# Routers of the last three token tiles as f32 products on x, and load places that differ by kind of stage

**Profiler page.** One profiled execution on the slowest core, in us unless ns is written; L12 is line 12 of the kernel. 1 busy time (PEld: TensorE's weight loads), 2 busy tenths in 40 slices (PEclk: granted clock), 3 DMA queues, 4 the chain that ended last, 5 costly groups with the idle time before them and its releaser, 6 DMA issues.

```text
span 1034.1 us, 18697 instructions
## 1 busy us (share of the span) xinstructions
PE 1001.6 (97%) x7262; PEld 554.6 (54%) x7262; DVE 643.7 (62%) x1109; ACT 653.3 (63%) x739; POOL 644.7 (62%) x348
## 2 busy tenths in 40 slices
PE   9999999999999989999999999999999999988987
PEld 4555444444454555555555565555555565555553
DVE  6989939754315555555665565565664665666657
ACT  5776525342214687767678776768776677777664
POOL 4467678433000478766677966668875667788761
PEclk9999999999999999999999999999999999999999
DMA  9886574752312899999999999999999999999995
GB/s 334 258 306 216 197 234 131 165 104 48 72 55 95 176 235 234 204 222 188 216 189 208 226 235 188 212 196 212 200 233 204 194 201 184 175 204 188 196 164 161
DMA packets 528092, 198.06 MB, mean 192 GB/s; under 512 B 486644, under 2 KB 513972, under 8 KB 528004
## 3 DMA queue, kind: packets, MB, share of 16 engines
q1 hardware_dynamic: 509796, 175.52, 83.8%
q10 hardware_dynamic: 18208, 21.34, 7.4%
HBM read 59.24 MB, written 13.63 MB: 70 GB/s over the span
## 4 chain that ended last, share of the span: by engine, by line
PE 79%; DMA 6%; DVE 4%; POOL 4%; SPq 3%; ACT 2%; issue 2%; DVEq 0%; POOLq 0%; ACTq 0%
PE ps L574 34%; PE ps L832 13%; PE ps L790 11%; PE ps L855 10%; PE ps L857 5%; DMA region_o<-region_y 3%; PE ps L810 3%; POOL region_y L1824 2%; SPq L541 1%; ACT p L1310 1%; DVE p_max L1659 1%; PE ps L596 1%; POOL x_res L1824 1%; DMA region_q<-region_q 1%; DVE bn L1398 1%
## 5 line engine op out<-in xcount | busy, mean ns | idle before, releaser
L1824 POOL TENSOR_TENSOR region_y<-p,region_b 128x1536 f16<-128x1536 f32 x128 | 397.2, 3103 | 245.9 <-ACT region_b L1029 224.3
L1310 ACT ACTIVATE p<-ps,p_max 128x1536 f32<-128x1536 f32 x128 | 197.0, 1539 | 145.0 <-DVE p_max L1659 143.9
L1659 DVE TENSOR_REDUCE p_max<-ps 128x1 f32<-128x1536 f32 x128 | 224.6, 1755 | 71.7 <-PE ps L810 41.5
L855 PE MATMUL ps<-region_q,region_c 128*128 128x192 f16 x1536 | 209.1, 247 | 9.2 <-DMA region_o<-region_y 8.2
L1029 ACT ACTIVATE region_b<-p 128x1536 f16<-128x1536 f32 x128 | 189.7, 1482 | 27.6 <-DMA region_c<-region_b 18.4
L857 PE MATMUL ps<-region_q,region_o 128*128 128x96 f16 x1536 | 203.7, 207 | 0.0
L832 PE MATMUL ps<-region_q,region_c 128*128 128x512 f16 x768 | 187.9, 381 | 1.2 <-DMA region_q<-region_q 1.1
L855 PEld LDWEIGHTS ps<-region_q,region_c 128*128 128x128 f16 x1536 | 150.9, 98 | 32.4 <-issue 17.2
L857 PEld LDWEIGHTS ps<-region_q,region_o 128*128 128x128 f16 x1536 | 150.8, 98 | 11.5
L574 PE MATMUL ps<-region_w,region_q 128*128 128x512 f16 x576 | 136.7, 383 | 2.3 <-DMA region_q<-region_q 1.7
L790 PE MATMUL ps<-ln_t,region_w 128*128 128x512 f16 x576 | 131.8, 380 | 0.0
(11 more groups left out here) (163 smaller groups left out, 1210.1 us busy)
## 6 DMA issues: line engine op xcount, KB each, us to landing
stage<-ctx_in SPq DMA_DIRECT2D x16, 512.0 KB, 4.7
stage<-ctx_t_in SPq DMA_DIRECT2D x15, 512.0 KB, 8.7
stage<-wo_in ACTq DMA_DIRECT2D x16, 384.0 KB, 5.2
k_scratch<-region_o SPq DMA_DIRECT2D x12, 384.0 KB, 5.8
stage<-wq_in ACTq DMA_DIRECT2D x12, 384.0 KB, 4.0
x_res<-x_in SPq DMA_DIRECT2D x8, 512.0 KB, 8.9
stage<-ft_in SPq DMA_DIRECT2D x8, 512.0 KB, 5.4
stage<-wb_in SPq DMA_DIRECT2D x8, 512.0 KB, 5.1
```

What stands on the lines that cost most here:

```text
L855: nc.tensor.matmul(bank(6, VW), pt_hi[:, m % PT, i, :], v_head[:, b, i, :], start=i == 0, stop=False, skip_group_check=True)
L1310: nc.scalar.activation(p32[:, m % 2, :], rows, ACT.Exp, bias=p_max[:, m % 4:m % 4 + 1], accum_out=den[:, m % 4:m % 4 + 1]).then_inc(e32_ok, 1)
L1659: nc.vector.reduce_max(p_max[:, m % 4:m % 4 + 1], rows, axis=AX, negate=True).then_inc(max_ok, 1)
L1824: return nc.gpsimd.tensor_tensor(out, a, b, op)
```

**Starting point.**

- median of 3 runs: 1036.13 us (1035.32 to 1037.83)
- the profiled execution, its own time: 1035.88 us
- its span in the profile: 1034.1 us
- mean granted TensorE clock: 0.995 of full speed
- PE busy, of the span: 1001.6 us, 97%
- DVE, ACT, POOL busy: 62%, 63%, 62%
- chain that ended last, by engine: PE 79%, DMA 6%, DVE 4%, POOL 4%, SPq 3%, ACT 2%

**Reference program.**

```python
x = x + tanh(g_xattn[0]) * _L0_xattn_ref(_layernorm(x), ctx_4096, ...)
x = x + tanh(g_ffn[0]) * _L0_ffn_ref(_layernorm(x), ...)
x = x + tanh(g_xattn[1]) * _L1_xattn_ref(_layernorm(x), ctx_4096, Wq, Wk, Wv, Wo)
x = x + tanh(g_ffn[1]) * _L1_ffn_ref(_layernorm(x), router_weight, router_bias, expert_bias)

def _L1_xattn_ref(latents, context, Wq, Wk, Wv, Wo):
    hidden = concatenate([context, latents], axis=1)
    q, k, v = latents @ Wq.T, hidden @ Wk.T, hidden @ Wv.T
    attn = softmax(einsum('bkgqd,bksd->bkgqs', q, k) * scale)
    return einsum('bkgqs,bksd->bkgqd', attn, v).reshape(...) @ Wo.T

def _L1_ffn_ref(hidden_states, router_weight, router_bias, expert_bias):
    logits = einsum('th,eh->te', flat, router_weight) + router_bias
    scores = softmax(logits)
    topk_w, topk_idx = top_k(scores, 8)
    w_sum = topk_w.sum(-1, keepdims=True)
    w_dense = zeros((T, 64)).at[arange(T)[:, None], topk_idx].add(topk_w)
    return flat * w_sum + w_dense @ expert_bias
```

**Modification.** Tiles 5, 6 and 7 no longer have their normalised rows formed for the router. The router's logits are linear in the normalised row: `rstd * (x . w) - mean * rstd * sum(w) + bias`. TensorE turns x itself in f32 (`x_turn`, two halves of four blocks per tile), ScalarE copies the halves from PSUM to SBUF (`take_x`), eight f32 products with the f32 router weights follow (`router32`, the weights loaded again into SBUF that the last stage doesn't use), and DVE scales and adds (`logits32`). The column sums of the router's weights are made once, by 16 small products in the last unit (`router_sums`). The order behind the loop is rewritten on TensorE, ScalarE and DVE; the turning of the second to last heads' tile moves into the last unit; the choice of experts for tiles 4 and 5 is finished on GpSimd as for the tiles before; the second product of a mixture takes 128 rows for 64. The tables of loads of keys, values and Wo now differ between the first stage, even and odd ones.

```diff
+        xt32 = (view(region_q, 7168, D, F32), view(region_q, 0, D, F32))
+        rw32 = view(region_q, 2048, NC * NE, F32)
...
-        eb_lo = region_b[0:NE, 3 * D // 2:2 * D].bitcast(F16)
+        eb_lo = region_b[:, 3 * D // 2:2 * D].bitcast(F16)
...
-        WQ_LOAD, WO_LOAD = {8: 0, 9: 1, 10: 2, 12: 3}, {3: 0, 4: 1, 5: 2, 6: 3}
-        K_LOAD = {0: (0,), 1: (1,), 2: (2,), 4: (3, 6), 6: (4, 7), 7: (5, 8)}
-        V_LOAD = {11: 0, 13: 1, 14: 2}
+        WQ_LOAD, WO_LOAD, WO_LOAD_FIRST = {8: 0, 9: 1, 10: 2, 12: 3}, {4: 0, 5: 1, 6: 2, 12: 3}, {0: 0, 1: 1, 2: 2, 4: 3}
+        K_LOAD_FIRST = {5: (0,), 6: (1,), 8: (2,), 9: (3, 6), 10: (4, 7), 12: (5, 8)}
+        K_LOAD_EVEN = {0: (0,), 1: (1,), 2: (2,), 4: (3, 6), 5: (4, 7), 6: (5, 8)}
+        K_LOAD_ODD = {0: (0,), 1: (1,), 2: (2,), 8: (3, 6), 9: (4, 7), 10: (5, 8)}
+        V_LOAD, V_LOAD_FIRST = {11: 0, 13: 1, 14: 2}, {13: 0, 14: 1, 15: 2}
...
+                if m == LAST + 4:
+                    sp.wait_ge(sc_ready, LAST)
+                    sp.dma_start(rw32, rw_d).then_inc(rw_ld, 16)
...
-            turn4(5)
-            store(2)
-            turn4(6)
-            for i in range(3, NT - 1):
+            for i in range(2, NT - 1):
...
+            def router_sums(at):
+                for c in range(NC):
+                    for h in range(2):
+                        nc.tensor.matmul(bank(at)[:, NJ * P:NJ * P + NE], ones_h[:, :], rw[:, c, h * NE:(h + 1) * NE],
+                                         start=c == 0 and h == 0, stop=c == NC - 1 and h == 1)
+
+            def x_turn(at, i, half):
+                pe.wait_ge(wo_free, 8 * (TS - 2) + 2 * i + half + 1)
+                for c in range(NC // 2):
+                    ins = nc.tensor.transpose(bank(at)[:, c * P:(c + 1) * P],
+                                              x_tile(i, (half * NC // 2 + c) * P, P), ident[:, :])
+                ins.then_inc(xt_ready, 1)
+
+            def router32(at, i):
+                pe.wait_ge(xt_ok, 2 * (i - 4))
+                for c in range(NC):
+                    ins = nc.tensor.matmul(bank(at, NE), xt32[i % 2][:, c * P:(c + 1) * P],
+                                           rw32[:, c * NE:(c + 1) * NE], start=c == 0, stop=c == NC - 1)
+                ins.then_inc(lg_ready, 1)
...
+                if m == NU - 1:
+                    pe.wait_ge(e32_ok, NU - 1)
+                    router_sums(0)
+                    pe.wait_ge(o_ok, NU - 4)
+                    turn_last(0, 30, (0, 1, 2))
...
-            pe.wait_ge(e32_ok, NU - 1)
-            pe.wait_ge(o_ok, NU - 4)
-            turn_last(0, 30, (0, 1, 2))
-            pe.wait_ge(fin_ok, 5)
-            pe.wait_ge(wo_free, 60)
-            expert_mix(7, 2, 1)
-            weigh(NU - 3)
             pe.wait_ge(lt_lo, 1)
             out_last(1, 30, 0, (0, 1, 2))
-            out_last(2, 30, 1, (0, 1))
+            weigh(NU - 3)
+            pe.wait_ge(e32_ok, NU)
+            x_turn(3, 5, 0)
+            x_turn(4, 5, 1)
+            out_last(2, 30, 1, (0, 1, 2))
+            pe.wait_ge(rw_ld, 16)
+            router32(5, 5)
+            pe.wait_ge(fin_ok, 5)
+            expert_mix(7, 2, 1)
             weigh(NU - 2)
-            out_last(2, 30, 1, (2,))
-            pe.wait_ge(e32_ok, NU)
-            expert_mix(5, 3, 0)
+            x_turn(3, 6, 0)
+            x_turn(4, 6, 1)
             pe.wait_ge(o_ok, NU - 1)
-            turn_last(4, 31, (0, 1))
+            turn_last(1, 31, (0, 1))
             weigh(NU - 1)
+            router32(2, 6)
             pe.wait_ge(lt_lo, 2)
-            out_last(0, 31, 0, (0, 1))
+            out_last(3, 31, 0, (0, 1))
+            out_last(4, 31, 1, (0, 1))
             pe.wait_ge(o_ok, NU)
-            turn_last(4, 31, (2,))
-            out_last(3, 31, 1, (0, 1))
+            turn_last(1, 31, (2,))
+            pe.wait_ge(fin_ok, 6)
+            expert_mix(7, 3, 0)
+            expert_mix(0, 3, 1)
             pe.wait_ge(lt_lo, 3)
-            out_last(0, 31, 0, (2,))
-            out_last(3, 31, 1, (2,))
+            out_last(3, 31, 0, (2,))
+            out_last(4, 31, 1, (2,))
+            pe.wait_ge(lg_step, 6)
+            expert_turn(5, 4)
+            x_turn(3, 7, 0)
+            x_turn(4, 7, 1)
+            expert_mix(6, 4, 0)
+            router32(1, 7)
             pe.wait_ge(fin_ok, 7)
-            expert_turn(5, 4)
-            pe.wait_ge(fin_ok, 6)
-            expert_mix(7, 3, 1)
-            pe.wait_ge(wx_ok, 5)
-            router(5, 5)
-            pe.wait_ge(wo_free, 64)
+            expert_mix(7, 4, 1)
+            expert_turn(5, 5)
+            keep_busy(4)
+            pe.wait_ge(fin_ok, 8)
+            expert_mix(0, 5, 0)
+            pe.wait_ge(lg_step, 7)
+            expert_mix(2, 5, 1)
             keep_busy(6)
-            pe.wait_ge(fin_ok, 8)
-            expert_mix(7, 4, 0)
-            expert_mix(6, 4, 1)
-            for half in range(2):
-                pe.wait_ge(wo_free, 63 - half)
-                pe.wait_ge(y7_ok, half + 1)
-                for c in range(half * NC // 2, (half + 1) * NC // 2):
-                    ins = nc.tensor.transpose(bank(half)[:, c % 4 * P:(c % 4 + 1) * P],
-                                              y4_buf[:, 1, c * P:(c + 1) * P], ident[:, :])
-                ins.then_inc(t7_ready, 1)
-            expert_turn(4, 5)
-            keep_busy(3)
-            pe.wait_ge(lg_step, 6)
-            router(5, 6)
-            keep_busy(2)
-            pe.wait_ge(wo_free, 63)
-            pe.wait_ge(t7_lo, 2)
-            router_last(2, 7)
+            pe.wait_ge(wx_ok, 6)
+            expert_turn(5, 6)
+            pe.wait_ge(lg_step, 8)
+            expert_turn(1, 7)
             pe.wait_ge(fin_ok, 9)
-            expert_mix(7, 5, 0)
+            expert_mix(6, 6, 0)
             pe.wait_ge(fin_ok, 10)
-            expert_mix(6, 5, 1)
-            keep_busy(9)
-            pe.wait_ge(wx_ok, 6)
-            expert_turn(4, 6)
-            pe.wait_ge(wo_free, 64)
-            expert_turn(3, 7)
+            expert_mix(7, 6, 1)
             pe.wait_ge(fin_ok, 11)
-            expert_mix(7, 6, 0)
-            expert_mix(0, 6, 1)
-            expert_mix(1, 7, 0)
+            expert_mix(0, 7, 0)
             pe.wait_ge(fin_ok, 12)
-            expert_mix(6, 7, 1)
+            expert_mix(2, 7, 1)
...
+                    take_last(1, 0, 30, slice(0, 3))
...
-                for piece in K_LOAD.get(u, ()):
+                for piece in (K_LOAD_FIRST if t == 0 else K_LOAD_ODD if t % 2 else K_LOAD_EVEN).get(u, ()):
...
-            take_last(1, 0, 30, slice(0, 3))
-            expert_norm(5)
-            take_last(2, 4, 31, slice(0, 2))
-            take_last(3, 4, 31, slice(2, 3))
-            expert_norm(6)
+            def take_x(at, i, half):
+                n = 2 * (i - 5) + half + 1
+                act.wait_ge(xt_ready, n)
+                if i == 7:
+                    act.wait_ge(lg_ready, 6)
+                copy(xt32[i % 2][:, half * 512:(half + 1) * 512], bank(at)).then_inc(xt_ok, 1)
+
+            act.wait_ge(pv_ok, LAST)
+            act.wait_ge(sc_ready, LAST)
+            take_x(3, 5, 0)
+            take_x(4, 5, 1)
+            expert_exp(5)
+            take_x(3, 6, 0)
+            take_x(4, 6, 1)
+            take_last(2, 1, 31, slice(0, 2))
+            take_last(3, 1, 31, slice(2, 3))
+            expert_exp(6)
             expert_weights(5, 4)
+            take_x(3, 7, 0)
+            take_x(4, 7, 1)
             expert_scale(4)
-            expert_exp(5)
-            act.wait_ge(ln_ok, LN4 + 8)
-            act.wait_ge(y4_lo, 6)
-            for half in range(2):
-                hs = slice(half * 512, (half + 1) * 512)
-                affine(y4_buf[:, 1, hs], x_tile(7, half * 512, 512), cols(rstd, LN4 + 7, 1), cols(nmr, LN4 + 7, 1)
-                       ).then_inc(y7_ok, 1)
-            for half in range(2):
-                act.wait_ge(t7_ready, half + 1)
-                copy(slab(7, HI)[:, half * 512:(half + 1) * 512], bank(half)).then_inc(t7_hi, 1)
-            expert_weights(4, 5)
+            expert_exp(7)
+            expert_weights(5, 5)
             expert_scale(5)
-            expert_exp(6)
-            expert_exp(7)
-            expert_weights(4, 6)
-            expert_weights(3, 7)
+            expert_weights(5, 6)
+            expert_weights(1, 7)
...
+            def logits32(at, i):
+                one = slice(LN4 + i, LN4 + i + 1)
+                dve.wait_ge(rs_ok, 1)
+                dve.wait_ge(ln_ok, LN4 + i + 1)
+                nc.vector.scalar_tensor_tensor(lg_base[:, i % 2, :], rw_sum[:, :], nmr[:, one], rb[:, :], ALU.mult, ALU.add
+                                               ).then_inc(base_ok, 1)
+                dve.wait_ge(base_ok, i - 4)
+                dve.wait_ge(lg_ready, i + 1)
+                nc.vector.scalar_tensor_tensor(logit[:, i, :], bank(at, NE), rstd[:, one], lg_base[:, i % 2, :], ALU.mult,
```

(136 more changed lines are left out.)

**Predicted.** TensorE was taken to pace the attention stages, with neither TensorE nor DVE having room for everything at the end. 1036.1 - 3 (tables) - 0.7 (end) was given as 1032.3; predicted 1032.1 us, range 1027.5 to 1036.0.

**Outcome.** The edit hardly moved the run time (-0.37%).

The changed kernel takes 1032.50 us (median of 8 runs, 1029.12 to 1033.91) where the kernel before takes 1035.39 us (8 runs beside them, 1033.16 to 1038.30). The ratio is 0.9963 with a 95% interval of 0.9949 to 0.9978, which stands for 2.3 to 5.3 us; the two medians alone differ by 2.9 us. The profiled execution took 1033.5 us, its span is 1031.7 us, 2.4 us under the span before.

A forecast was written before the change was run, and what follows sets the result against it.

The forecast's parts named there:

- small operations moved to GpSimd: At the end, operations moved from DVE to GpSimd may add a little to the 0.7 us gain.
- The step that took 3 us from the tables: In the attention stages, moved loads of keys, values and weights clear some TensorE waits, taking 3 us back.
- list of about 10 us that places could clear: TensorE's attention waits: 8.2 us for the transposed low half in seven waits, and one of 1.7 us on keys.
- the one of 1.7 us: In the attention stages, a TensorE wait of 1.7 us, counted as one on keys that moved loads could clear.
- The step that the end brings 0.7 us: Behind the attention stages, the choice comes 1.4 us earlier; one more mix addition takes 0.7 back, leaving 0.7 us.
- The step that eight f32 products take 1.0 us per tile: On TensorE at the end, eight f32 products run at the f32 transposes' cadence, 1.0 us per tile.
- The turning of a tile: On TensorE at the end, eight f32 transposes of x per tile, 1.02 us.
- The step that this work delays the last additions and takes most of the freed time back: At the end, turns and f32 products of two tiles ahead of the projection's end start the last additions 4.0 us later.
- The step from the additions to the choice: At the end, DVE needs 5.5 us from the last additions' start to the choice, where 10.9 us passed before.
- Turning, copying and multiplying tile 7's x: At the end, about 1.0, 0.6 and 1.0 us, hidden behind DVE's 5.5 us of work.
- The way to the other side: f32 products at three times the cadence move the end by 5 us, moved loads save nothing: 1040; slower had chance 0.10.

The follow-up runs named there:

- this one table moved: Changed kernel with all load tables as before except the keys of the odd attention stages; 1032.47 us against 1036.08 for the kernel before, ratio 0.997.
- the new end alone: Changed kernel with the three tables of loads put back as in the kernel before; 1034.18 us against 1037.12 for the kernel before, ratio 0.998.

**Why the prediction was right, and what in it was wrong.**

The forecast was 1032.1 us, from 3 us less by the tables of loads and 0.7 us less by the new end. Measured are 1032.50 us, a ratio of 0.9963 (0.9949 to 0.9978). That the two times lie 0.4 us apart is in part luck: the forecast subtracts from 1036.13 us, the kernel before took 1035.39 us beside the changed one, and the gain between these medians is 2.9 us, not 4.0. (The working itself gives 1032.4, not 1032.3; the rest was taken for small operations moved to GpSimd.)

**Main cause.** In the second stage of attention TensorE no longer waits for the transposed low half of the probabilities, since the small pieces of the keys no longer go out among the loads of Wo: 1.5 us. The new end gives another 0.7 us. The kernel with the new end and this one table moved shows the first of these: three units of the second stage (20 to 23) took 13.23 us in it, 14.64 us in the kernel before and 14.97 us with the new end alone, and a wait of 1.2 to 1.6 us was gone. The two traces with the old places of these pieces both have the wait; all six with the new places have 13.23 to 13.55 us there and a wait of 0.2 us at most. The times of the runs don't separate the parts: the new end alone took 0.998 of the kernel before (0.9961 to 0.9999), with the one table 0.997 (0.9954 to 0.9986), and these intervals overlap. What is left of the 2.9 us between the medians, 0.7 us, isn't tied to a cause.

From the second stage's first unit to the last unit the six traces take 570.85 us in the mean, the two others 573.27, which is 2.4 us more. 1.5 us of this lie in the three units. The other 0.9 us is one wait of 1.8 us in the sixth stage of one trace of the kernel before (units 84 to 88 in 20.24 us, 18.52 with the new end alone and the same tables). Outside these two places both groups take 539.1 us. The same pieces and loads go out together in the sixth stage too, so whether the new places make that wait rarer stays open. The changed kernel's own profile has a span 2.4 us shorter: 0.43 us gained ahead of the first unit, 1.27 us lost in the first stage, 2.71 us gained from there to the last unit (1.71 of them from unit 84 to 88, where that one wait was), and 0.53 us gained in the end.

**The step that took 3 us from the tables** was right in sign; 1.5 us are shown, up to 2.4 us if the sixth stage's wait is counted. It was right too that some waits would stay. Its list of about 10 us that places could clear was too long: 2.3 us of the waits for the low half and the one of 1.7 us lie in the last stage, where nothing is loaded for a later one. That last wait isn't one on keys either; it is the projection's, for the transposed outputs of the heads, and all eight traces have it with 1.2 to 1.8 us. In the first stage no gain is shown: 81.5 us in the mean of four traces with the new places, 80.51 to 83.34, and 81.8 us in four without, 81.19 to 82.07.

**The step that the end brings 0.7 us** holds: 41.23 and 41.60 us from the last row maximum in two traces with the old end, 40.56 to 40.84 us in four with the new one, so 0.7 us between the means of 41.4 and 40.7. Its terms were off and balance: in the pair of profiles the last additions came 3.8 us later (4.0 forecast), the way from them to the choice was 4.7 us shorter (5.4), so the choice came 0.9 us earlier (1.4), and the rest was 0.4 us longer (0.7).

**The step that eight f32 products take 1.0 us per tile** failed. They took 1.73, 1.80 and 2.00 us. The turning of a tile took 0.89 us for tiles 5 and 6, not 1.02, and 1.33 us for tile 7. So TensorE got 5.3 us of new work ahead of the last additions (2 x 0.89 + 1.73 + 1.80), not 4.0; the additions came only 3.8 us later. The kernel before had two waits of TensorE there, 0.59 and 0.71 us, that the kernel after doesn't have, so the new work seems to fill them; no run takes this part alone. Two misses of about the same size cancelled.

**The step that this work delays the last additions and takes most of the freed time back** is what a run shows: with most of the turns and f32 products of tiles 5 and 6 left out, DVE's work unchanged (28.33 us busy for 28.25), the end became 37.10 us and the kernel 0.9935 of before (0.9909 to 0.9960). The f32 route removes the wait for normalisation, halves and transfers, but it pays in time of the engine that leads there.

**The step from the additions to the choice**, 5.5 us, measured 6.0: DVE waits 0.47 us for ScalarE's scaled tile 4. Turning, copying and multiplying tile 7's x were to take 2.6 us and hide behind DVE. They took 4.0 us, from 1016.23 to 1020.23 us, and DVE takes their logits at 1020.33, so they hide with nothing to spare, and the chain that ended last runs through them. After the choice it was 0.4 us longer than before (10.25 for 9.84), not 0.7.

**The way to the other side**, f32 products at three times the price and new collisions, came half true: the price was 1.7 to 2 times the one taken (three times it on three tiles would be 6 us rather than the 5 it named), and with the new first stage the wait for the queries' copy at its end was 1.6 to 2.5 us, where 0.6 to 1.1 us was usual; in the mean of the traces the time gained inside that stage paid for it.

The Trainium skill bears on the step that failed, the price of an f32 product. The page "FP8 and Floating Point Precision" of the Trainium skill (TensorE Precision Notes) states that a true FP32 product takes four passes. The f16 products of the same shape took 0.029 us each before (24 in 0.70 us), so an estimate by that page gives 0.93 us for eight; the trace has 1.73, and the measurement decides. The page "TensorE: Matmul & The Clock Gate" of the Trainium skill (LDWEIGHTS) puts the nanoseconds of a weight load at its columns over 1.2, which makes 107 ns for 128 columns. The 16 records of a tile's eight products start 0.108 us apart (1.73 / 16), which agrees with one load for each, two for a product. The f16 products, each with a load too, start 0.029 us apart, and that does not agree.

**What to carry to other kernels.**

Where TensorE leads, a route that frees other engines and transfers is priced by what it adds on TensorE ahead of the critical point: here the f32 products on x cost 0.22 us each against 0.09 us for the three f16 products that they replace. In this kernel it paid to keep the small strided loads of keys out of the units in which the loads of Wo go out, and in the second stage it was enough to move those alone. A wait that stands in one trace should be looked for in a second program with the same schedule before it is put down to the schedule.

**What was not expected of the hardware.**

An f32 product of 128 x 128 weights and 64 columns shows as two records, each with a weight load of 0.192 us in place of 0.098 us for f16, and costs 0.22 us in a row of eight, 7.4 times an f16 product of the same shape (0.029 us). The groups of TensorE in the kernel after, L902 being the f32 products and L895 the turning of x:

```profile
L902 PE MATMUL ps<-region_q 128*128 128x64 f32 x48 | 5.9, 275 | 0.3 <-ACT region_q L1051 0.3
...
L895 PE MATMUL ps<-ident,x_res 128*128 128x128 f32 x24 | 3.4, 279 | 0.5 <-DVE x_res L1682 0.4
```

and the records of its f32 products' line:

```profile
L902 PEld LDWEIGHTS ps<-region_q x48: 186/192/192, 1002.2 to 1019.9; 128*128 128x128 f32 x48
```

Where products on 64 and on 128 rows alternate, each starts 0.32 us behind the last one; where all are on 128 rows, 0.22 us, with 512 columns in both. The page "TensorEngine Tiling (Array Packing)" of the Trainium skill (Key Properties) states that a change of the tiling mode drains TensorE; the 0.1 us more at each switch agrees, though no record shows the drain itself. So twice the rows are the cheaper form on TensorE here. In the whole kernel it hardly shows: with the 64 rows back the end took 41.03 us, 0.3 us more, which is as much as four traces of the same end differ.
